# First edge stage of a graph network: every sixth batch instead of every seventh summed by one-hot products, and two more pieces scaled on ScalarE

## The diff under test

`Spread(7, 26)` becomes `Spread(6, 30)`: every sixth batch is picked, 30 in all. A pair now has 12 iterations for its 14 steps, and the list `when` lays them out: two steps in the first iteration, two in the seventh, one in each of the others. One-hot builds and flushes follow the same list. `ND`, the number of a batch's eight pieces that ScalarE scales (`act_Da`), goes from 3 to 5, and VectorE (`dve_D`) keeps three.

```diff
--- before.py
+++ after.py
@@ -707,6 +707,7 @@
                 self.turn_of = {b: k for k, b in enumerate(self.by_pool)}
                 self.W, self.W2, self.ng = 448, 896, 7
                 self.first = 2 * M + 9
+                self.when = [u * 2 * M // 14 for u in range(14)]
                 n2 = n // 2
                 self.parts = [[arena.get(3, CB * P, dt=BF16) for _ in range(2)] for _ in range(2)]
                 self.OH = [arena.get(CB, self.W2, dt=BF16) for _ in range(2)]
@@ -723,10 +724,10 @@
                         return self.pick_of[b]
                 return None
 
-            def at(self, i):
-
-                s, u = divmod(i - self.first, 2 * self.M)
-                return (s, u) if 0 <= s < self.n // 2 and u < 14 else (None, None)
+            def turns(self, i):
+
+                s, v = divmod(i - self.first, 2 * self.M)
+                return [(s, u) for u in range(14) if self.when[u] == v] if 0 <= s < self.n // 2 else []
 
             def act_cut_1(self, e, b, R2, O_):
                 j = self.pick_of[b]
@@ -762,10 +763,11 @@
 
             def dve_onehot(self, e, i):
 
-                s, v = divmod(i + 1 - self.first, 2 * self.M)
-                if not 0 <= s < self.n // 2 or v >= 14 or v % 4 >= 2:
-                    return
-                q, h = v // 4, v % 4
+                for s, u in self.turns(i + 1):
+                    if u % 4 < 2:
+                        self.onehot(e, s, u // 4, u % 4)
+
+            def onehot(self, e, s, q, h):
                 if 4 * s + q >= 1:
                     before = 14 * s + 4 * (q - 1) + 2 + h if q else 14 * (s - 1) + 12 + h
                     e.wait_ge(self.step.of(0), self.step.at(before))
@@ -778,10 +780,11 @@
 
             def pe_step(self, e, i):
 
-                s, u = self.at(i)
-                if s is None:
-                    return
-                j, h = u // 2, u % 2
+                for s, u in self.turns(i):
+                    self.step_of(e, s, u // 2, u % 2)
+
+            def step_of(self, e, s, j, h):
+                u = 2 * j + h
                 e.wait_ge(self.oh.of(0), self.oh.at(8 * s + j // 2 * 2 + h))
                 if u < 2:
                     e.wait_ge(self.c3.of(0), self.c3.at(2 * s + h))
@@ -796,10 +799,11 @@
 
             def dve_flush(self, e, i, accT):
 
-                s, v = divmod(i - 2 - self.first, 2 * self.M)
-                if not 0 <= s < self.n // 2 or v % 2 or v >= 14:
-                    return
-                j = v // 2
+                for s, u in self.turns(i - 1):
+                    if u % 2:
+                        self.flush(e, s, u // 2, accT)
+
+            def flush(self, e, s, j, accT):
                 e.wait_ge(self.step.of(0), self.step.at(14 * s + 2 * j + 1))
                 a = flat(accT)[:, j * self.W:(j + 1) * self.W]
                 e.tensor_tensor(a, a, self.acc, ALU.add).then_inc(self.flushed.of(0), 1)
@@ -807,9 +811,9 @@
         def L0_edges():
             meet = new_stage()
             NR = 8
-            ND = 3
+            ND = 5
             accT = arena.end(NBLK, P)
-            pk = Spread(7, 26)
+            pk = Spread(6, 30)
             Gs = [arena.get(CB, 2 * P) for _ in range(NR)]
             eT = [arena.get(GE) for _ in range(2)]
             sR = [arena.get(GE, dt=F16) for _ in range(2)]
```

## What the kernel has to compute

```python
# layer 0, both directions of every edge
mi = concat([x[src_bi], x[tgt_bi], ef_bi], 1)
h = relu(layernorm(mi @ msg_w1 + msg_b1, ln1_g, ln1_b)) @ msg_w2 + msg_b2
agg = segment_sum(h, tgt_bi, num_segments=3125)
# layer 1: softmax of the edge weights over equal src, taken in the same stage
seg_max = segment_max(e, src); p = exp(e - seg_max[src]); seg_sum = segment_sum(p, src)
```

## Where the time went without the edit

| What | Before |
|---|---|
| median of three runs | 6210.68 us (6208.37 to 6212.76) |
| profiled execution, its own time | 6207.84 us |
| its span | 6206.1 us |
| TensorE busy | 4958.3 us (80%) |
| VectorE busy | 4599.0 us (74%) |
| ScalarE busy | 3624.3 us (58%) |
| GpSimd busy | 4072.7 us (66%) |
| mean granted TensorE clock | 0.862 of full speed |

### One profiled run, no edit

One profiled execution on the slowest core, in us unless ns is written; L12 is line 12 of the kernel. 1 busy time (PEld: TensorE's weight loads), 2 busy tenths in 40 slices (PEclk: granted clock), 3 DMA queues, 4 the chain that ended last, 5 costly groups with the idle time before them and its releaser, 6 DMA issues.

```text
span 6206.1 us, 94645 instructions
## 1 busy us (share of the span) xinstructions
PE 4958.3 (80%) x27053; PEld 3501.9 (56%) x27130; DVE 4599.0 (74%) x13379; ACT 3624.3 (58%) x12258; POOL 4072.7 (66%) x3715
## 2 busy tenths in 40 slices
PE   3899999999999999568777863777777765888885
PEld 2777777777777777434444442555555452444443
DVE  4899998999999999567777764666666664666665
ACT  3777777777777777156666642555555533444442
POOL 3788888788888888366666645665666616666663
PEclk6888898898999998788988876888888887989887
DMA  7767777776666666346565544555555523444442
GB/s 207 157 151 178 177 180 172 178 175 160 155 157 152 157 157 131 76 133 168 167 170 164 164 131 123 169 170 166 172 167 172 169 65 108 132 134 131 130 136 87
DMA packets 652763, 938.46 MB, mean 151 GB/s; under 512 B 105208, under 2 KB 362354, under 8 KB 651970
## 3 DMA queue, kind: packets, MB, share of 16 engines
q1 hardware_dynamic: 432546, 583.92, 30.3%
q0 software_dynamic: 219680, 348.31, 26.5%
HBM read 616.90 MB, written 318.36 MB: 151 GB/s over the span
## 4 chain that ended last, share of the span: by engine, by line
DVE 34%; PE 29%; another core or an unknown queue 13%; issue 12%; ACT 7%; POOL 4%; DMA 1%; DVEq 0%; SPq 0%; ACTq 0%; POOLq 0%
PE PS L2567 5%; PE PS L1936 3%; DVE arena L1816 3%; DVE arena L1736 3%; PE PS L2274 3%; DVE arena L1183 2%; PE PS L1711 2%; DVE arena L1076 2%; POOL tab L1382 2%; ACT arena L2341 2%; DVE arena L1056 2%; DVE arena L1139 2%; DVE arena L1148 2%; DVE arena L1123 2%
## 5 line engine op out<-in xcount | busy, mean ns | idle before, releaser
L1749 POOL DMA_INDIRECT arena<-T,srcI x2112 | 2016.6, 955 | 1380.9 <-issue 552.9
L1382 POOL DMA_INDIRECT tab<-arena x680 | 1128.9, 1660 | 242.7 <-issue 205.1
L1736 DVE TENSOR_TENSOR_SCAN arena<-arena,PS 128x512 f32<-128x512 bf16 x588 | 749.2, 1274 | 709.1 <-remote 476.0
L1720 ACT ACTIVATE arena<-PS 128x512 f32<-128x512 f32 x588 | 347.7, 591 | 1235.1 <-remote 810.3
L1400 POOL DMA_INDIRECT arena<-T,srcI x784 | 806.1, 1028 | 300.4 <-issue 280.3
L1816 DVE TENSOR_SCALAR arena<-PS,nodeid 128x512 bf16<-128x512 f32 x908 | 627.4, 738 | 144.3 <-remote 96.1
L2567 PE MATMUL PS<-arena 128*128 128x512 bf16 x2323 | 613.4, 414 | 72.7 <-issue 35.1
L1936 PE MATMUL PS<-arena 128*128 128x396 bf16 x2800 | 576.5, 361 | 61.3 <-issue 53.8
L792 PE MATMUL PS<-arena 128*128 128x448 bf16 x2184 | 557.6, 415 | 7.1 <-issue 6.2
L996 PE MATMUL PS<-We,arena 65*128 65x256 f32 x1568 | 486.9, 392 | 92.3 <-DVE arena L1056 55.4
L1711 PE MATMUL PS<-ident,arena 128*128 128x128 f32 x2352 | 398.2, 294 | 194.9 <-ACT arena L1720 114.5
(11 more groups left out here) (321 smaller groups left out, 11184.7 us busy)
## 6 DMA issues: line engine op xcount, KB each, us to landing
H<-arena SPq DMA_DIRECT2D x784, 256.0 KB
arena<-keepR SPq DMA_DIRECT2D x294, 256.0 KB
arena<-wF SPq DMA_DIRECT2D x98, 512.0 KB
arena<-T,srcI POOLq DMA_INDIRECT x2896
arena<-in_ea64T SPq DMA_DIRECT2D x98, 256.0 KB
arena<-sH SPq DMA_DIRECT2D x98, 256.0 KB
arena<-dH SPq DMA_DIRECT2D x98, 256.0 KB
arena<-S SPq DMA_DIRECT2D x98, 256.0 KB
```

What stands on the lines that cost most here:

```text
L1382: e.indirect_dma_start(out=tabs[k % KT], out_offset=at_rows(iA[b % 10][:, c:c + 1]), in_=X2[n % 3][:, c, :], in_offset=None, compute_op=AL ...
L1736: ins = e.tensor_tensor_scan(s[b % n][:, h, :], kR[g % 6][:, h0:h0 + CB * P], src[h], s[(b - 1) % n][:, h, CB * P - 1:CB * P] if b else in ...
L1749: e.indirect_dma_start(out=dst[:, c, :], out_offset=None, in_=T_tab, in_offset=at_rows(srcI[:, CB * b + c:CB * b + c + 1])).then_inc(gs.of ...
```

## Expected

GpSimd was taken to pace the first edge stage at 12.2 us per batch, with TensorE almost fitting beside it. Of the 32 us taken off GpSimd, two thirds, about 20 us, counted as gain: 6190 us, range 6165 to 6235 us.

## On the chip

Run time went up by 3.2%.

The changed kernel takes 6406.37 us (median of 9 runs, 6387.95 to 6443.96) against 6209.84 us of the kernel before beside it; the ratio is 1.0325, 95% interval 1.0303 to 1.0346. The forecast was 6190 us.

The account below looks back on a forecast made before the run.

Parts of the forecast that it names:

- GpSimd sets the pace, and 32 us come off it: First edge stage: GpSimd paces at 12.2 us per batch; four batches fewer save 16 scatters, 32 us.
- two thirds of the saving: First edge stage: of GpSimd's 32 us, about 20 us were counted as gained.
- TensorE nearly fits, at 12.05 us of work per batch: First edge stage: TensorE goes from about 11.55 to 12.05 us per batch, beside GpSimd's 12.0, and almost fits.
- The added one-hot matmuls: TensorE, first edge stage: 4 x 84 matmuls at 0.26 us add 87 us, against some 110 us of slack.
- The granted clock, on which the forecast leaned: TensorE, first edge stage: clock 0.88 to 0.93, expected to stay up with fewer gaps.
- VectorE gets lighter, ScalarE takes two more scalings in idle time: First edge stage: VectorE drops 88 us of scalings, adds 23 us of builds plus flushes and cuts; ScalarE absorbs 129 us.
- The way to the other side: First edge stage: TensorE paces at 12.3 us per batch, stalling 1 to 2 us at fifteen places; 6240 us; slower 0.26.
- the sum itself: First edge stage: per batch TensorE reaches 12.05 us, GpSimd falls to 12.0; about 20 us gained, 6190 us.

## Looking back

### Why the prediction was wrong

The forecast was 6190 us, faster, with 6165 to 6235 us as the range; the kernel took 6406.37 us, 196 us slower than 6209.84 us.

**The main cause.** It is where the change puts the one-hot steps in the loop, not how much work they are. A pair of batches has fourteen steps, and every second one is followed, in VectorE's next iteration, by a flush near its head. With every seventh batch picked, these steps stood in TensorE's short iterations. With every sixth, fourteen steps go onto twelve iterations, and four of the seven come to stand at the end of TensorE's long iterations. Behind three of these four VectorE stands in front of the flush, 141.7 us in 1400 us where it was 1.4, with its whole iteration behind it. The fourth shares its iteration with the first step of the next block: there VectorE stands 44.3 us in front of a one-hot build, where it was 0, and TensorE 28.2 us for the flush. The kernel before with nothing changed but the start of the steps, one iteration later, took 6432.42 us; with the flush put some 5 us later in VectorE's iteration as well it was back at 6218.02 us, the wait down from 200.0 to 0.6 us. That shows what such a wait can cost in the kernel before; it does not say how much of the 196 us is that wait. In the changed kernel the same move of the flush took the wait from 141.7 to 11.2 us and the time only to 6400.21 us, as the waits of VectorE's masks (27.4 to 77.1 us) and of TensorE for the flush (28.2 to 72.6 us) grew instead. The changed kernel with the same work and its steps laid out so that six of seven flush steps are in short iterations, and no two blocks meet in one, took 6268.70 us, so 138 of the 196 us are the layout alone. The other 58 us come with the double steps as far as the trace tells: in that kernel VectorE idles 114.5 us per 1400 us in front of one-hot builds, which was 0 before. No run took the double steps away, so how much of these 58 us is that wait and how much the added matmuls stays open, and so does how the 138 us divide between the flush wait and the two blocks that meet in one iteration.

**GpSimd sets the pace, and 32 us come off it.** Right of the kernel before, and of no use after: with fewer batches to scatter GpSimd waited 199.0 us between 250 and 2350 us for ScalarE's copy of what it scatters, where it had waited 12.6. The forecast counted two thirds of the saving, about 20 us, as gain, on the premise that the next engine in line has only its own work as a limit. That term came to nothing.

**TensorE nearly fits, at 12.05 us of work per batch.** This was the question that the forecast asked, and the wrong one. Its work was not the limit: its busy share fell from 94 to 96% down to 89 to 90% while a batch went from 12.15 to 13.31 us. The added one-hot matmuls took 45 us of busy time where 87 us were counted. The granted clock, on which the forecast leaned, was 0.89 to 0.91 over stretches of 400 us, against 0.88 to 0.93 before, so it does not account for the loss; in single long iterations it does add to the waits, as where sixteen matmuls took 7.0 us at 0.52 and 3.5 us at 1.00.

**VectorE gets lighter, ScalarE takes two more scalings in idle time.** Right in direction: VectorE's busy time fell by 41 us, ScalarE's rose by 117 us against 129 forecast. In the kernel before, moving the two scalings alone changed nothing (6215.77 us, ratio 0.9997, interval 0.9981 to 1.0013). In the changed kernel it is worth 61 us (6467.77 us with three pieces on ScalarE), as VectorE's iteration is then in the chain.

**The way to the other side: iterations with two steps, the second one behind VectorE's flush, 1 to 2 us at fifteen places, 6240 us.** Its own terms (0.1 us more for each of 180 batches is 18 us, fifteen stops are 15 to 30 us) on top of 6211 us come to 6244 to 6259 us. The mechanism exists, and was mis-sized: each such stop of TensorE was 3.5 us (28.2 us in 8 stops of the 1400 us stretch). The larger part was not in it at all: the opposite wait, of VectorE for TensorE's step, 5.2 us each at 27 of the 61 flushes of that stretch, because the step's iteration had changed from short to long. The diff had it in plain sight: `first` is odd in both kernels, the period's length and the list `when` are not the same, and TensorE's loop runs `pe_Z` in odd iterations only (line 1045 of the kernel before). 

**The step that failed** is the sum itself, which sets 12.05 us of TensorE's work beside GpSimd's 12.0 us per batch and so finds a gain: it added and took away busy times per batch and never laid the steps on the two kinds of iteration. The runs showed 13.31 us per batch in its place, and no engine above 90% busy; the steps laid out anew gave 138 of the 196 us back with the same work.

### What to carry to other kernels

When engines are coupled by semaphores at 93 to 96% of busy time, the order of waits inside an iteration can be worth more than the work, as it was here: in the kernel before, shifting the fourteen steps of a pair by one iteration cost 221 us, and moving one instruction some 5 us later in VectorE's program gave them back. Before a periodic job is spread over a loop with long and short iterations, write down for each step the iteration it falls in, the iteration that must wait for it, and what stands behind that wait; if the period's length changes, do it again. Place a wait that another engine satisfies at the end of its iteration late in one's own, unless that engine waits for the answer in the same iteration: in the changed kernel, where TensorE does, the same move left the time at 6400.21 us.

### What the runs showed of the hardware that was not expected

Fewer scatters were not less GpSimd time: between the two kernels the scatters went from 680 to 664 and their busy time from 1128.9 to 1134.5 us, the mean from 1660 to 1709 ns. The profile's spans on GpSimd are rough, and no run here tells why one scatter became longer. TensorE's matmuls of 448 columns went the other way: 2520 of them took 602.4 us of busy time, 0.239 us each, where 2184 had taken 557.6 us, 0.255 us each, so the 336 added cost 45 us and not the 87 us of the forecast. No run here tells why.
